# Moving the product with gamma from VectorE to GpSimd in the experts' layer normalisation

## What was changed

GpSimd makes the product with gamma, in place in `f_s`, at lag 7 of its own frames, behind `xb_s` of lag 5. VectorE waits for `fg_mul` and makes only the last sum. Its small operation `chain(first + 6)`, which stood between product and sum, now stands ahead of the waits. GpSimd's stream has two more frames at its end.

```diff
@@ gpsimd @@
                     pool.tensor_tensor(by_graph(m.xb_s[:, k, :]), by_graph(grp(m.X, s)),
                                        m.shift_beta[:, :].unsqueeze(1).to_broadcast([P, GRP, D]), ALU.add)\
                         .then_inc(xb_ready, 1)
-
-            run_straight(step, 5)
+                if f.live(7):
+                    s, k = f.group(7), f.slot(7, 4)
+                    pool.wait_ge(f_ready, GRP * (s + 1))
+                    pool.tensor_tensor(by_graph(m.f_s[:, k, :]), by_graph(m.f_s[:, k, :]),
+                                       m.gamma[:, :].unsqueeze(1).to_broadcast([P, GRP, D]), ALU.mult)\
+                        .then_inc(fg_mul, 1)
+
+            run_straight(step, 7)
@@ vector @@
                 chain(first + 5)
                 if f.live(6):
                     s, q, k = f.group(6), f.slot(6, 4), f.slot(6, 4)
-                    v.wait_ge(f_ready, GRP * (s + 1))
+                    chain(first + 6)
                     v.wait_ge(xb_ready, s + 1)
-                    v.tensor_tensor(by_graph(m.f_s[:, q, :]), by_graph(m.f_s[:, q, :]),
-                                    m.gamma[:, :].unsqueeze(1).to_broadcast([P, GRP, D]), ALU.mult).then_inc(fg_mul, 1)
-                    chain(first + 6)
                     v.wait_ge(fg_mul, s + 1)
```

## What the kernel has to compute

```python
def _L1_ffn_ref(x, Wr, br, W1, b1, W2, b2, gamma, beta):
    ...
    h = gelu(einsum('nd,edf->enf', xf, W1) + b1[:, None, :])      # F = 256
    y = einsum('enf,efd->end', h, W2) + b2[:, None, :]
    out = einsum('ne,end->nd', w_dense, y).reshape(B, S, D)       # the two best experts
    out = _layer_norm(out + x, gamma, beta)      # (v - mean) * rsqrt(var + 1e-5) * gamma + beta
    return out
...
x = x + _L1_ffn_ref(_layernorm(x, axis=-1), ...)
```

## Where the time went without the edit

| what | value |
|---|---|
| time, median of 3 runs | 731.96 us (730.47 to 748.84) |
| time of the profiled execution | 730.66 us |
| its span | 727.8 us |
| TensorE busy | 663.6 us (91%) |
| VectorE busy | 593.1 us (81%) |
| ScalarE busy | 460.7 us (63%) |
| GpSimd busy | 354.4 us (49%) |

### Profiler output for the unedited kernel

One profiled execution on the slowest core, in us unless ns is written; L12 is line 12 of the kernel. 1 busy time (PEld: TensorE's weight loads), 2 busy tenths in 40 slices (PEclk: granted clock), 3 DMA queues, 4 the chain that ended last, 5 costly groups with the idle time before them and its releaser, 6 DMA issues. The chain is left out here.

```text
span 727.8 us, 19946 instructions
## 1 busy us (share of the span) xinstructions
PE 663.6 (91%) x5305; PEld 619.7 (85%) x5306; DVE 593.1 (81%) x2399; ACT 460.7 (63%) x1287; POOL 354.4 (49%) x644
## 2 busy tenths in 40 slices
PE   5879999999999669999999995799999999999990
PEld 3679989998998558889999885699999999999990
DVE  6849998877778769988888785366889989999998
ACT  1547888888885627878787880235656566565653
POOL 2546777677654344434443301233655646556452
PEclk9989999999999989999999995699999999999995
DMA  8824363121001003212221210233344444444423
GB/s 219 234 88 128 111 195 90 58 67 52 16 9 59 2 30 88 89 67 87 78 73 65 94 59 29 64 110 109 110 146 136 138 138 136 146 137 137 141 83 101
DMA packets 92662, 71.22 MB, mean 98 GB/s; under 512 B 6572, under 2 KB 84150, under 8 KB 92598
## 3 DMA queue, kind: packets, MB, share of 16 engines
q1 hardware_dynamic: 91440, 69.96, 30.7%
q10 hardware_dynamic: 1158, 0.53, 0.4%
HBM read 28.98 MB, written 8.45 MB: 51 GB/s over the span
## 5 line engine op out<-in xcount | busy, mean ns | idle before, releaser
L324 POOL TENSOR_SCALAR sb_z<-sb_X,sb_rstd_both,sb_shift_both 128x128 f32<-128x128 f32 x256 | 120.4, 483 | 125.5 <-PE banks L317 43.8
L1227 PE MATMUL banks<-sb_zT,sb_MASK 128*128 128x128 f32 x1024 | 136.9, 277 | 1.6 <-DVE sb_MASK L1320 1.6
L1240 PE MATMUL banks<-sb_w2x,sb_uT 128*128 x1024 | 135.8, 276 | 0.0
L1302 ACT ACTIVATE sb_uT<-banks 128x512 f32<-128x512 f32 x128 | 76.4, 597 | 87.1 <-PE banks L1227 87.0
L1227 PEld LDWEIGHTS banks<-sb_zT,sb_MASK 128*128 128x128 f32 x1024 | 126.1, 194 | 2.0 <-ACT sb_zT L1292 2.0
L1240 PEld LDWEIGHTS banks<-sb_w2x,sb_uT 128*128 128x128 f32 x1024 | 125.2, 193 | 0.2
L332 ACT ACTIVATE sb_p_s<-sb_l_s,sb_nmax 128x128 f32<-128x128 f32 x256 | 100.4, 409 | 5.3 <-DVE sb_l_s L671 3.2
L1202 POOL TENSOR_TENSOR sb_xv<-sb_z,sb_e_s 128x512 f32<-128x512 f32 x32 | 40.9, 1277 | 124.5 <-issue 96.2
L449 POOL TENSOR_SCALAR sb_h_s<-sb_p_s,sb_rden,sb_nought 128x128 f32<-128x128 f32 x128 | 68.7, 550 | 62.3 <-DVE sb_rden L693 62.3
L324 POOL TENSOR_SCALAR sb_z<-sb_X,sb_run_rstd,sb_run_shift 128x128 f32<-128x128 f32 x128 | 57.2, 459 | 20.9 <-DVE sb_run_shift L143 16.0
L317 PE MATMUL banks<-sb_consts,sb_z 128*128 128x128 f32 x384 | 60.9, 283 | 7.0 <-POOL sb_z L324 5.5
(11 more groups left out here) (210 smaller groups left out, 1585.8 us busy)
## 6 DMA issues: line engine op xcount, KB each, us to landing
sb_MASK<-sb_w1x SPq DMA_DIRECT2D x124, 128.0 KB, 2.0
sb_X<-in_x SPq DMA_DIRECT2D x32, 256.0 KB, 3.3
sb_adj_in<-in_adj SPq DMA_DIRECT2D x32, 256.0 KB, 3.4
sb_x_copy<-sb_X SPq DMA_DIRECT2D x32, 256.0 KB, 2.3
sb_e_s<-d_b SPq DMA_DIRECT2D x32, 256.0 KB, 3.3
out_x<-sb_adj_in SPq DMA_DIRECT2D x32, 256.0 KB, 2.3
sb_MASK<-sb_mask SPq DMA_DIRECT2D x32, 128.0 KB, 3.1
sb_mask<-sb_MASK SPq DMA_DIRECT2D x32, 128.0 KB, 2.0
```

The lines of the kernel that those rows point to most:

```text
L324: i = pool.tensor_scalar(z[:, j * D:(j + 1) * D], m.X[:, bass.ds(s * W + j * D, D)], rstd[:, j:j + 1], shift[:, j:j + 1], ALU.mult, ALU.add)
L1227: i = pe.matmul(bk[:, H_B + j % 2, n * P:(n + 1) * P], m.w1_top[:, q, TOPK * j + n // CH, (n % CH) * P:(n % CH + 1) * P], m.zT[:, q, j * D ...
L1240: i = pe.matmul(bk[:, Y_B + j, n * D:(n + 1) * D], m.g_s[:, j % 2, (n * CH + c) * P:(n * CH + c + 1) * P], w2[:, bass.ds(e[n] + c * D, D)] ...
L1302: act.activation(m.g_s[:, j % 2, :], bk[:, H_B + j % 2, :], ACT.Gelu).then_inc(g_ready, 1)
```

## Timing with the edit

The edit cost 2.2% of the run time.

The kernel after takes 750.3 us (median of 5 runs, 744.34 to 758.25) against 733.35 us for the kernel before in the same comparison: a ratio of 1.022, with a 95% interval of 1.0131 to 1.031. It is about 17 us slower. The interval lies above 1, so the kernel after is slower, but 1.02 lies inside it, so whether it is slower by over 2% stays open. The chip now and then runs the same kernel slower as a whole, and the ratio leaves such executions out (748.84 us before, 758.25 us after), which the medians do not. The profiled execution of the kernel after has a span of 753.4 us, that of before 727.8 us. Each kernel's runs spread over more than 10 us, so a difference of two profiled spans tells where time goes, and the ratio how much.

What follows compares the result with a forecast made beforehand. The prediction took TensorE as the bound, with VectorE having little idle time: 732.0 us, plus 2.7 for held small operations, minus 0.7 at the tail, gives 734 us, range 728 to 743.

Steps and rivals of the forecast that it cites:

- what bounds the stage: From 640 to 670 us TensorE sets the pace, busy 30.00 of 30.00 us; VectorE is busy 27.96 of the 30.
- the exchange isn't free: Per frame VectorE loses a 0.68 us product, GpSimd gains a pass of about 1.27 us, which holds a small VectorE operation.
- The mechanism: While GpSimd made its sum, 647.28 to 648.55, an eight-element VectorE product took 1.04 us and ended as GpSimd did.
- GpSimd had room: From 640 to 670 us GpSimd is busy 16.41 of 30 us, so it can take the added pass.
- the cost per frame: New pass holds one small VectorE operation about 0.8 us against 0.68 saved: 0.1 us worse, 2.7 us in 28 frames.
- the term that I had priced: The hold of one small VectorE operation under GpSimd's new pass, about 0.8 us per frame.
- the end: After VectorE's last sum starts at 724.25, GpSimd's 1.27 us per product against VectorE's 0.68 + 0.69 gains only 0.7 us.
- the right branch: Each of GpSimd's three passes in a row holds VectorE: 0.5 us per frame, 748 us; slower by over 2%: 0.11.

## Review

### Why the prediction was wrong

**The measured outcome and its main cause.** I forecast 734 us in a range of 728 to 743, and the kernel takes 750.3 us, 1.022 times the kernel before (1.0131 to 1.031). The main cause is that GpSimd's new pass is one instruction of 1.3 us and that operations of VectorE on SBUF are held until it ends, its copies of W1 above all: they were busy for 71.3 us after the change against 29.7 us before, and TensorE waited 15.6 us for them against 1.6 us. A pass like it added alone, with a result that nobody reads, makes the kernel 1.0535 times as long (774.65 us); taking the product from VectorE and giving it to nobody brings 0.9883 (727.77 us). With four passes of one input over 128x128 in the place of the product (1.75 us in all against 1.30 us), the kernel is as fast as before (735.58 us, ratio 1.0, 0.996 to 1.0039) and TensorE is full again. That run changed two things, the inputs and the length of a piece. Its trace has small operations that begin inside a piece and end with it (a piece to 655.12, an operation on 128x8 to 655.13, 0.37 us where it takes 0.15 us free), so one input doesn't spare VectorE the hold, and the short pieces are what is left to explain the gain. A product of two inputs in short pieces, which would show it directly, wasn't run.

**Right: what bounds the stage, and that the exchange isn't free.** I took TensorE to be full and VectorE to be near its limit. Relieving VectorE alone left TensorE full at 30.00 of 30 us and won only at the end. The mechanism, an operation of VectorE that ends only when GpSimd's pass ends, was read rightly from one row of the kernel before (1.04 us for eight elements), and it is what cost the time. GpSimd had room in the steady frames, as I said.

**Wrong: what the hold falls on.** The step that failed was the cost per frame, "hold one for about 0.8 us per frame against the 0.68 saved: 0.1 us worse", 2.7 us in all. It counts one small operation under the new pass and puts VectorE's four copies of W1 at nothing, without a word on them. Before the change these copies began 0.87 us ahead of GpSimd's first pass and took 0.90 us. In one frame of the kernel after they start inside the passes and three of them are held, one by each pass: the four took 3.95 us. All copies together were busy for 41.6 us more than before, while the small operations that I had priced took 5.0 us less (73.2 against 78.2 us). With the copies alone put in a form that isn't held, the kernel takes 741.42 us (ratio 1.0123) and not 750.3 us, while the same edit costs nothing in the kernel before (732.77 us, ratio 1.0006). So about half of the loss is the held copies, as the medians have it; the intervals (1.0092 to 1.0153 and 1.0131 to 1.031) leave that share wide. About 9 us remain with unheld copies. There the small operations took 22.3 us more than in the kernel before with the same edit (91.0 against 68.7 us from 500 us on), about 0.8 us in each of 28 frames against the 0.68 us saved. So the term that I had priced was close to right where the copies can't be held. What it did to TensorE was larger: it waited 3.9 us for freed banks, and the end was 2.6 us longer, where my sum had 2.7 us and a gain of 0.7 us. The remaining 2 to 3 us of the 9 aren't accounted for.

The Trainium skill states the rule behind the hold (SBUF — State Buffer, section "Who interferes with whom"): a VectorE instruction with two SBUF inputs contends with a GpSimd instruction that reads SBUF, and so does a copy or scalar operation in a mode that uses both ports: "Whoever issues first gets the shared pair for the whole instruction". The traces agree: eight elements wait as long as 256, up to the end of a GpSimd instruction that reads SBUF, whether that has two inputs (1.04 us under a pass of 1.27 us) or one (0.37 us under a piece of 0.45 us), and terms that read a bank and one SBUF tensor kept their 0.34 us. The Trainium skill (same page and section) has `tensor_reduce` as never contending on this chip, and all 132 reductions agree, at 407 to 421 ns.

**Wrong: the end.** I forecast a gain of 0.7 us because VectorE's queue gets shorter. The end grew from 18.9 to 21.3 us. I had set 1.27 us of GpSimd against 1.37 us of VectorE per group, and left out that GpSimd's queue also holds the sum with shift_beta, which waits for a slot that VectorE frees: four passes in a row from 743.28 to 749.03, with VectorE waiting 2.54 us for the first product.

**The chances.** I named the right branch ("if each of GpSimd's three passes in a row holds VectorE", 748 us) and gave slower by over 2% a chance of 0.11. That branch took 0.5 us per frame without a working and had small operations in mind, not the copies, so that its 748 us lies near the measured 750.3 us is in part luck. The row that I based the mechanism on already had the operation held for seven times its free time; a hold of that size on an engine busy for 27.96 of 30 us deserved the larger chance.

### What to carry to other kernels

Before work goes from VectorE to GpSimd, list every VectorE operation that could meet the new pass, not only the one that lies there now: a series of short copies can lose up to a whole pass for each. A long pass of GpSimd over SBUF is to be priced by what it holds, here 42 us for 32 added passes of 1.3 us, and not by GpSimd's idle time. Where such a pass is wanted, short pieces are the first thing to try: four of 128x128 with one input cost nothing that shows (ratio 1.0), though they didn't make the product, which takes two inputs. VectorE's copies as a reduction brought 1.0123 against 1.022.

### What was unexpected of the hardware

- An operation of VectorE on eight elements per partition took 1.04 to 1.26 us beside a pass of GpSimd with two inputs and 0.15 to 0.17 us alone; beside GpSimd's one-input pieces of 128x128, about 0.44 us each, it was held as well, but only to the end of the piece (0.25 and 0.37 us).
- The costs hang together through order: moving the pass into GpSimd's idle time, away from the other two, brought 744.16 us and not the 728 to 736 us expected. The copies were still held in part of the frames (403 ns in the mean where they take 289 ns free), by two passes that had not held them before the change. That the late frames keep themselves late, since GpSimd's passes and VectorE's copies both follow TensorE's progress, fits the frames from 601 to 710 us, but no run here shows it by itself.
- It isn't VectorE alone that waits. In the run with the product moved, GpSimd's pass that began 0.21 us after VectorE's copies had started took 1.41 us where the next free one took 1.26 us.
